# Third layer of a four-layer graph network: edges in groups of 128 instead of 256, counts as stationary operand, block sums placed by a one-hot matmul

**Trace summary.** The page is one execution under the profiler, slowest core; times in us unless marked ns, Lnnn a source line. Parts: engine busy times, 40 slices in busy tenths (PEclk is TensorE's granted clock), DMA queues, the critical chain, the costliest instruction groups (busy, mean ns, idle before and its releaser), DMA issues. The chain is left out here.

```text
span 6703.4 us, 163321 instructions
## 1 busy us (share of the span) xinstructions
PE 5671.4 (85%) x53590; PEld 4872.9 (73%) x53590; DVE 4413.1 (66%) x13861; ACT 3291.3 (49%) x9076; POOL 4340.9 (65%) x5026
## 2 busy tenths in 40 slices
PE   5999999999837777777777759999969999999995
PEld 5878888888636666677666647666558999999994
DVE  7666666666555555555555579988767777777775
ACT  4777777777636666666666635666620000000000
POOL 5777777777647777777777712222237777777773
PEclk8999999999956766766776669999979999999996
DMA  2222222222221111111111100000012222222221
GB/s 64 64 62 64 63 62 64 64 64 61 50 45 27 27 27 27 27 27 27 27 27 27 27 4 1 0 0 1 0 28 46 46 46 46 46 46 46 46 46 27
DMA packets 313542, 250.99 MB, mean 37 GB/s; under 512 B 181216, under 2 KB 207921, under 8 KB 313137
## 3 DMA queue, kind: packets, MB, share of 16 engines
q0 software_dynamic: 135168, 139.49, 12.9%
q1 hardware_dynamic: 178292, 110.49, 6.0%
HBM read 244.77 MB, written 4.86 MB: 37 GB/s over the span
## 5 line engine op out<-in xcount | busy, mean ns | idle before, releaser
L504 POOL DMA_INDIRECT xg<-table,idx x2848 | 2733.8, 960 | 991.5 <-issue 867.3
L504 POOL DMA_INDIRECT xg<-in_x,idx x1376 | 1339.5, 974 | 424.4 <-issue 417.5
L605 DVE TENSOR_SCALAR match<-tile_key 128x512 bf16<-128x512 bf16 (+1 forms) x4716 | 1297.8, 344 | 376.6 <-PE bank L625 353.9
L625 PEld LDWEIGHTS wide<-split,match 128*128 128x128 bf16 x14112 | 1159.2, 98 | 238.5 <-issue 183.6
L625 PE MATMUL wide<-split,match 128*128 128x192 bf16 x14112 | 1292.9, 246 | 0.1
L625 PE MATMUL bank<-split,match 128*128 128x192 bf16 x9408 | 901.7, 246 | 0.0
L1553 ACT ACTIVATE msg<-msg 128x512 f32<-128x512 f32 x196 | 123.6, 630 | 1527.7 <-DVE msg L1590 1527.7
L1040 PE MATMUL bank<-ident,mask 128*80 128x128 f32 x1568 | 373.1, 418 | 527.2 <-ACT mask L1113 527.2
L625 PEld LDWEIGHTS bank<-split,match 128*128 128x128 bf16 x9408 | 787.9, 98 | 0.0
L1352 ACT CAST counts<-bank 128x400 bf16<-128x400 f32 (+3 forms) x784 | 592.6, 763 | 370.0 <-PE bank L1305 369.7
L1419 POOL TENSOR_TENSOR node_sum<-node_sum,rows 128x8 f32 (+3 forms) x784 | 243.5, 311 | 747.1 <-DVE rows L1387 622.8
(11 more groups left out here) (266 smaller groups left out, 8588.6 us busy)
## 6 DMA issues: line engine op xcount, KB each, us to landing
attr<-in_edge_attr SPq DMA_DIRECT2D x196, 256.0 KB
xg<-table,idx POOLq DMA_INDIRECT x2848
xg<-in_x,idx POOLq DMA_INDIRECT x1376
src_b<-in_src_looked_up SPq DMA_DIRECT2D x49, 384.0 KB
src_b<-in_src_looked_up SPq DMA_DIRECT2D x49, 256.0 KB
attr<-in_edge_attr SPq DMA_DIRECT2D x196, 64.0 KB
idx<-in_src SPq DMA_DIRECT2D x588, 4.0 KB, 1.6
si_all<-si_row SPq DMA_DIRECT2D x1, 3136.0 KB, 11.6
```

The lines of the kernel that those rows point to most:

```text
L504: nc.gpsimd.indirect_dma_start(xg[:, r, c, 0:D + (layer == 1)], None, table[layer][:, :], bass.IndirectOffsetOnAxis(ap=idx[:, r, c:c + 1], ...
L605: last = nc.vector.tensor_scalar(self.match[:, j % 2, t - PIECES[j][0], :], self.tile_key[:, :], float(t + 1), None, ALU.is_equal)
L625: last = nc.tensor.matmul(self.at[c], self.match[:, j % 2, t - PIECES[j][0], c * P:(c + 1) * P], self.split[:, t].rearrange("p k d -> p (k ...
```

**Old kernel.**

| what | us |
|---|---|
| median of 3 runs (6705.07 to 6706.71) | 6705.22 |
| the profiled execution's own time | 6705.15 |
| its span in the trace | 6703.4 |
| TensorE matmul busy | 5671.4 (85%) |
| VectorE busy | 4413.1 (66%) |
| ScalarE busy | 3291.3 (49%) |
| GpSimd busy | 4340.9 (65%) |
| count matmuls L1305, 3136 | 601.9 |
| copies of counts L1352, 784 | 592.6 |
| one-hots of cells L1396, 1568 | 622.9 |
| one-hots of low bits L1394, 1568 | 386.8 |
| adds to node_sum L1419, 784 | 243.5 |

**Computes.**

```python
x = _layernorm(x + _L0(...)); x = _layernorm(x + _L1(...))     # layers 1 and 2
# third layer, _L2_gnn_ref(x, src, dst, 3)
h = x * where(deg_out > 0, deg_out, 1.0)[:, None] ** -0.5
agg = segment_sum(h[src], dst, num_segments=n)
prop = agg * where(deg_in > 0, deg_in, 1.0)[:, None] ** -0.5
x = _layernorm(x + prop * (1 + 1/2 + 1/3))
x = _layernorm(x + _L3(...))                                    # fourth layer
```

**Modification.** Groups have 128 edges. Segments are given as (width, groups in a block, blocks); a unit of one or two groups shares one copy by ScalarE. Counts are now the stationary operand, with up to 128 window columns of a block, and the three parts of the rows (192 columns) stream. The block's sum comes out with its window columns on the partitions; a one-hot matrix (`place`) multiplies it to columns relative to the block's lowest node, ScalarE copies that out of PSUM, and GpSimd makes one add of 128 columns a block. The groups' bases are computed by VectorE (`group_windows`) in the last four steps of the first layer; the prologue only spreads the lowest and highest node of each group. The splitting of rows in three parts moves from the third layer's start into its first block, with the casts on ScalarE. The final fold of two halves of `node_sum` becomes a plain transpose of 64 rows.

```diff
-GP = 256
-BLK = 14
-SEG_W = (8, 12, 17, 20)
-HI = NT + 1
+GP = 128
+SEGS = ((4, 32, 12), (7, 18, 22), (9, 14, 28), (11, 11, 36))
+UNIT = [2 if NT * w <= BANK else 1 for w, _, _ in SEGS]
+UNITS = [g // u for (_, g, _), u in zip(SEGS, UNIT)]
+HALF_HI = (NT + 1) // 2
...
 # TensorE, one count
-for c in range(PAIR):
-    for h in range(2):
-        last = nc.tensor.matmul(pC[b][:, h * BANK:h * BANK + HALF_HI * w], lo_hot[:, b, c, :],
-                                cell_hot[:, b, c, h * HALF_HI * w:(h + 1) * HALF_HI * w],
-                                start=(c == 0), stop=(c == PAIR - 1))
+cols = (NT if UNIT[s] == 2 else HALF_HI) * w
+for h in range(2):
+    last = nc.tensor.matmul(pC[b][:, h * BANK:h * BANK + cols], lo_hot[:, b, h if UNIT[s] == 2 else 0, :],
+                            cell_hot[:, b, h * cols:(h + 1) * cols], start=True, stop=True)
...
 # TensorE, mixing of a block
-if j < NT:
-    nc.tensor.matmul(pB[par][:, 0:BLK * w], split[:, t, 0:2, :], cols, ...)
-else:
-    nc.tensor.matmul(pB[par][at:at + D, 0:BLK * w], split[:, t, 2, :], cols, ...)
+for t in tiles:
+    last = nc.tensor.matmul(pB[par][:, 0:3 * D], counts[:, par, t, :], split[:, t].rearrange("p k d -> p (k d)"),
+                            start=(t == 0), stop=(t == NT - 1))
+def put(k, par):
+    nc.tensor.matmul(pP[par], sum_cols[:, par, :], place[:, par, :], start=True, stop=True).then_inc(g_placed, 1)
...
 # VectorE, result of a block
-nc.vector.tensor_copy(block_sum[:, par, 0:BLK * w], pB[par][:, 0:BLK * w]).then_inc(g_out, 1)
+nc.vector.tensor_scalar(place[:, par, :], iota0[:, :], round_rel[:, par:par + 1], None, ALU.is_equal)
+nc.vector.tensor_reduce(sum_cols[:, par, 0:D], pB[par][:, 0:3 * D].rearrange("p (k d) -> p d k", k=3), AX,
+                        ALU.add).then_inc(g_out, 1)
...
 # ScalarE
+def take(k, par):
+    nc.scalar.copy(block_sum[:, par, :], pP[par][0:D, :]).then_inc(g_block, 1)
...
 # GpSimd
-for g in range(BLK):
-    to = node_sum[:, bass.ds(held[g], w)]
-    nc.gpsimd.tensor_tensor(to, to, block_sum[:, par, g * w:(g + 1) * w], ALU.add).then_inc(g_added, 1)
+to = node_sum[0:D, bass.ds(held[0], P)]
+nc.gpsimd.tensor_tensor(to, to, block_sum[:, par, :], ALU.add).then_inc(g_added, 1)
...
 # VectorE, last four steps of the first layer
+if not ahead(i):
+    group_windows(of_groups, r)
...
 # TensorE, after the third layer
-last = nc.tensor.matmul(bank[j % 2][:, (t - t0) * D:(t - t0 + 1) * D], node_sum[:, t * P:(t + 1) * P], fold[:, :], ...)
+transposes(pe, D, 7, s_turn, s_used)
```

More of the change, by code:

```diff
@@ L104, in over_blocks @@
 def over_blocks(eng, block_step):
[L106 to L110, removed]
-        if s == 0:
[L112 to L116, removed]
+    for s, (_, _, count) in enumerate(SEGS):
+        before = s - 1 if s else None
+        block_step(s, 0, 0, before, before)
+        block_step(s, 1, 1, s, before)
+        if s == 0:
+            block_step(s, 2, 0, s, s)
+            block_step(s, 3, 1, s, s)
+        with eng.Fori(2 if s == 0 else 1, count // 2) as j:
+            block_step(s, 2 * j, 0, s, s)
+            block_step(s, 2 * j + 1, 1, s, s)
 class Chain:
@@ L157, in build_program @@
         src_hi = sb("src_hi", [P, G * C])
[L158 to L161, removed]
+        from_base = sb("from_base", [P, G * C])
+        low_g = sb("low_g", [Q, PER_Q])
+        high_g = sb("high_g", [Q, PER_Q])
+        rel = sb("rel", [P, NB])
+        low_block = sb("low_block", [P, NB])
+        start_b = sb("start_b", [1, NB], i32)
         cells = sb("cells", [P, CELLS], f16)
[L163 removed]
         in_deg = sb("in_deg", [P, NT])
@@ L174, in build_program @@
         stat = sb("stat", [P, 8, NT])
+        base_g, dst_g = (rows[:, 1].rearrange("p t d -> p (t d)")[:, k * NG:(k + 1) * NG] for k in range(2))
+        high_row = sb("high_row", [1, NG])
         WeBD = sb("WeBD", [P, P])
@@ L208, in build_program @@
             diag = sb("diag", [Q, 2, Q], f32, ps)
+            diag_g = sb("diag_g", [Q, 2, PER_Q, Q], f32, ps)
+            s_diag_g, s_spread, s_taken = (sem(n, ps) for n in ("s_diag_g", "s_spread", "s_taken"))
+            low_banks = [bank[j][:, 0:4 * Q] for j in range(4)]
+            high_banks = [wide[0:1, 0:4 * Q], wide[0:1, BANK:BANK + 4 * Q]]
             span = sb("span", [1, 2], f32, ps)
             steps = sb("steps", [1, P], f32, ps)
[L211 to L216, removed]
             s_idx, s_zero, s_w, s_iota, s_v = (sem(n, ps) for n in ("s_idx", "s_zero", "s_w", "s_iota", "s_v"))
@@ L291, in _ @@
                     by_group = byrow[0][:, :].rearrange("q (b e) -> q b e", b=PER_Q)
[L292 to L312, removed]
+                    nc.vector.tensor_reduce(low_g[:, :], by_group, AX, ALU.min)
+                    chain.then(nc.vector.tensor_reduce(high_g[:, :], by_group, AX, ALU.max))
+                    eye = ident[0:Q, 0:Q].unsqueeze(1).to_broadcast([Q, PER_Q, Q])
+                    for k, ends in enumerate((low_g, high_g)):
+                        last = nc.vector.tensor_tensor(diag_g[:, k], eye, ends[:, :].unsqueeze(2).to_broadcast([Q, PER_Q, Q]), ALU.mult)
+                    last.then_inc(s_diag_g, 1)
                     dve.wait_ge(s_row1, 1)
@@ L322, in _, with take_group @@
                     chain.then(nc.vector.tensor_copy(passes[0:1, 0:1], span[0:1, 1:2]))
+                    def take_group(to, from_, j):
+                        return nc.vector.tensor_copy(to.rearrange("p (q b) -> p b q", b=PER_Q)[:, 4 * j:4 * j + 4, :],
+                                                     from_.rearrange("p (b q) -> p b q", b=4))
+                    dve.wait_ge(s_spread, 1)
+                    for j in range(2):
+                        last = take_group(high_row[0:1, :], high_banks[j], j)
+                    last.then_inc(s_taken, 1)
+                    for j in range(4):
+                        take_group(base_g, low_banks[j], j)
+                    dve.wait_ge(s_spread, 2)
+                    for j in range(2):
+                        take_group(high_row[0:1, :], high_banks[j], 2 + j)
                     dve.wait_ge(s_w, S_W_ALL)
@@ L346, in _ @@
                         nc.vector.memset(start_i[0:1, k, lag + G:G + 2 * RING], 0)
-                    dve.wait_ge(s_base, 2)
+                    dve.wait_ge(s_base, 1)
                     dve.wait_ge(s_kept, 16)
[L349 to L353, removed]
                     for b in range(2):
@@ L412, in _ @@
                     last.then_inc(s_base, 1)
-                    pe.wait_ge(s_endsg, 1)
+                    pe.wait_ge(s_diag_g, 1)
                     pe.wait_ge(s_kept, 16)
[L415 to L418, removed]
+                    for j in range(4):
+                        nc.tensor.matmul(low_banks[j], ones[0:Q, :], diag_g[:, 0, 4 * j:4 * j + 4, :].rearrange("q b e -> q (b e)"), start=True, stop=True)
+                    for j in range(4):
+                        if j == 2:
+                            pe.wait_ge(s_taken, 1)
+                        last = nc.tensor.matmul(high_banks[j % 2], ones[0:Q, 0:1], diag_g[:, 1, 4 * j:4 * j + 4, :].rearrange("q b e -> q (b e)"),
                                                 start=True, stop=True)
[L420 to L423, removed]
+                        if j % 2:
+                            last.then_inc(s_spread, 1)
         npasses = nc.values_load(passes[0:1, 0:1], min_val=1, max_val=PASSES_MAX)
-        npasses_g = nc.values_load(passes[0:1, 1:2], min_val=1, max_val=GPASSES_MAX)
         S = {n: sem(n) for n in (
@@ L1281, in build_program @@
             key = sb("key", [P, G * C + COLS], f32, ls)
-            off = rows[:, 0].rearrange("p (k t) d -> p k (t d)", k=1).rearrange("p k (h x) -> p (k h) x", h=2)
+            off = sb("off", [P, 2, max(g * n for _, g, n in SEGS)], f32, ls)
             split = sb("split2", [P, NT, 3, D], bf16, ls)
@@ new lines, in put, with block_step @@
+                        def put(k, par):
+                            pe.wait_ge(g_out, k + 1)
+                            need(pe, g_block, k - 1)
+                            nc.tensor.matmul(pP[par], sum_cols[:, par, :], place[:, par, :], start=True, stop=True).then_inc(g_placed, 1)
+                        def block_step(s, j, par, s1, s2):
+                            k, unit, units = FIRST_BLOCK[s] + j, unit_of(s, j), UNITS[s]
+                            for u in range(units):
+                                count(unit + u, (units * par + u) % 2, s)
+                                if u and s1 is not None:
+                                    if u == 1:
+                                        if s == 0 and isinstance(k, int) and k == 1:
+                                            pe.wait_ge(g_cast, 6)
+                                        pe.wait_ge(g_kept, unit)
@@ L1335, in block_step @@
                                         need(pe, g_out, k - 2)
-                                    mix(k - 1, 1 - par, w1, slots[g - 1])
-                        pe.wait_ge(g_split, 5)
```

(105 more changed lines are left out.)

202 lines of the change are left out of this document (118 added, 84 removed).

**Effect.** Run time went down by 2.7%.

The kernel takes 6525.18 us, median of 4 runs (6522.24 to 6527.81), against 6705.22 before (4 runs): a ratio of 0.973, 95% interval 0.9718 to 0.9742, so about 180 us less. The profiled execution's span is 6524.0 us, 179.4 less than before. One pass over the list was enough, as before: 4802 mixing matmuls are 98 blocks of 49.

The account below looks back on a forecast made before the run. The prediction took the third layer's segments as bound by VectorE, then TensorE: 760 us, plus 40 for waits and 20 for start and tail, 820 against 975. With 15 us back and 10 lost outside, 160 less: 6545 us, range 6490 to 6620.

Parts of the forecast that it names:

- The wide segments before were bound by TensorE, the narrow ones by VectorE: Third layer before the change: TensorE, busy 250 of 250 us, bounds its wide-window end; VectorE bounds its narrow-window start.
- VectorE needs 144, 172, 185 and 207 us after: Third layer's four segments: one-hots at 0.34 to 0.43 us a chunk, plus about 1 us a block.
- its allowance: Third layer: 20 us for the start (low clock, subtractions in the first block) and the tail, beside 40 us for waits.
- TensorE needs 83, 152, 194 and 250 us: Third layer's four segments: about 15,600 columns a block at about 2.25 columns a nanosecond, 6.9 us a block.
- ScalarE needs up to 245 us in the last segment, by 0.62 us a copy: Third layer's last segment: copies of 550 columns take about 0.62 us each, so ScalarE needs up to 245 us.
- The three engines lie close, so 40 us for waits and 20 for start and tail; 820 us in all: Third layer: 760 us of engine work plus 40 and 20 us makes 820 us, 155 less than before.
- the 760 of the engines' work: Third layer's four segments: the later engine in each gives 144, 172, 194 and 250, or 760 us.
- Outside the layer 15 us back and 10 us lost: Fold's end and prologue give back perhaps 15 us; windows computed in the first layer's last steps take perhaps 10.
- The granted clock could fall to its lower level in the whole layer, giving 7030 us: Third layer, way to a slower kernel: 1.52 million columns take about 1300 us, kernel about 7030; chance of slower 0.06.

**Why the prediction was right.**

The time forecast was 6545 us with a range of 6490 to 6620, and the chip gave 6525. The main cause of the 180 us is in the four segments of the third layer, one for each window width, 925 us before and 804 after. It is no single part of the change. With groups of 128 edges but the old loops around them (counts streaming in the mixing, one copy and one add a group) the segments took 963 us and the kernel 6733; with all of the new loops on the old groups of 256 they took 948 us. Each part alone makes the segments longer, and together they save 121 us. Small groups halve the columns that TensorE counts (1.12 to 0.60 million by the code): issuing the count matmuls twice brought the segments to 994 us. They become an advantage only where units (the groups that share a buffer and a copy), slots (the mixing between two counts) and results are cut so that the other engines keep up: one group to a unit and a copy instead of two cost 85 us. The other 74 us between the old loops on small groups (963) and single copies in the new loops (889) belong to the turned mixing (counts stationary, rows streaming), its even slots, larger blocks and the one placed add, which were not tried apart. 28 of them lie in the first segment (201 and 173 us), where with the old loops the trace shows GpSimd's 14 adds a block setting the pace: two blocks took 15.2 to 15.4 us where they had taken some 12.6 before VectorE had to wait for adds, up to 2.0 us at a time.

Point by point:

- *The wide segments before were bound by TensorE, the narrow ones by VectorE.* This held for the widest two, TensorE busy 256.7 of 258.3 and 297.3 of 297.4 us, and for the narrowest, VectorE 162.3 of 169.0. At width 12 neither was full, TensorE 193.1 and VectorE 184.2 of 200.9.
- *VectorE needs 144, 172, 185 and 207 us after* (the first sums to 143 by its own 0.34 us a group). It set the first two segments, at 152.5 and 175.6 us. The first holds the 7 us of subtractions that the forecast had put in its allowance.
- *TensorE needs 83, 152, 194 and 250 us.* It set the last segment at 266.5 us: halving ScalarE's copies left it at 266, and taking a third of the mixing's columns away shortened it by 14 us. In the third, 209.5 us, the same removal saved 17. The step is right in kind and short by 16 us in each. What it left out is seen once a block in the last segment, 36 blocks long: 0.25 us for the two matmuls that place the sum, and a wait of 0.27 us for ScalarE's copy at the first counts, 9 and 10 us in all.
- *ScalarE needs up to 245 us in the last segment, by 0.62 us a copy.* Mis-sized, but without effect: the copy of 550 columns takes 0.67 us and starts every 0.64, so 254 us plus the placed sums, right behind TensorE. With the mixing lightened it became the limit at 252 us.
- *The three engines lie close, so 40 us for waits and 20 for start and tail; 820 us in all.* The layer took 817, against 975. The sum fits in part by luck: the segments took 44 us more than the 760 of the engines' work, but 32 of these are TensorE's term being too small in the last two and 7 are the subtractions, which belong to the start; start and tail outside the segments took 13.
- *Outside the layer 15 us back and 10 us lost.* The loss was 9.0 us in the first layer, in whose last steps the windows are computed. The gain was mis-sized: the shorter prologue gave 8.3 and the transposes 15.0, 23 together.
- *The granted clock could fall to its lower level in the whole layer, giving 7030 us.* It did not: it stood at that level for the first segment's start, where TensorE was busy 3 to 4 of 12 us, which makes 0.91 there, and at 0.99 to 1.00 in the other segments.

The forecast 160 us miss about 20 of the 180. Eight of those are the larger gain of the prologue and transposes, three lie in the layer itself and one in the first layer's last steps. Another 8 lie in the part behind, with the fourth layer, whose code is unchanged. From its first copy to its last sum of messages that layer takes 1647 us in the trace before and 1636 after, but also 1647 with the counts issued twice and 1635 to 1638 in the other five experiments. In the two executions with 1647 us VectorE waits 13.0 us for gathered rows, in three waits, in the others 3 to 6 us, in one. So no changed code of the layer makes this difference. Since the repeated runs of the kernel before lie within 2 us of each other and those after within 6, it seems to go with the kernel and not with the execution; why was not tried.

What the forecast did not see, though its sum came out, is that the two halves of the change depend on each other. Small groups under the old loops were expected at about 835 us, before they ran, and the chip gave 963. The forecast's sum takes the largest of TensorE's, VectorE's and ScalarE's work. It leaves out an engine, GpSimd, whose adds and the pauses ahead of them take about 7.7 us a block there, some 216 us for the first segment's 28. And it leaves out the time that short units with two buffers lose between engines: in the other three segments, 762 us, VectorE waited 97 us at the two slots of each block that hold 24 or 25 mixing matmuls. For the new loops an allowance of 40 us fitted, with the luck told above; for the old ones on small groups the expected 835 us were 128 short.

The mixing's rate can be held against a page. In this trace 49 matmuls of 192 columns, each with its own weight load, took 4.22 us with the last one's 0.25 us in it, 82.8 ns apart; with 128 columns, in the run without the third part, 49 took 2.91 us, 56 ns apart. The Trainium skill, "TensorE: Matmul & The Clock Gate", section "Back-to-back issue gap", gives N/2.4 + 2.5 ns for an isolated matmul at full clock, 82.5 and 55.8 ns, and about 81 ns at 128 columns for a stream of weight loads and matmuls. The streams here keep to the isolated gap.

**What to carry to other kernels.**

When a pipeline over several engines is cut finer, work out each engine's time for one unit and count the handshakes of it too: here groups half as large cost 38 us in the old loops, with a copy and an add for each, and gained 121 us in new loops with one add a block and, in three of four segments, two groups to a copy. Count every engine, also one that was idle most of the time: GpSimd's adds had been off the path at 256 edges a group and set the pace of the narrowest windows at 128. Before saying which of two engines near 95% is the limit, lighten one of them: with only half of each copy made, ScalarE's busy time in the last segment fell by 86 us without moving the end. A gain of an engine's columns is worth only as much as the next engine allows, here 14 us in the last segment for a third of the mixing's columns, before ScalarE became the limit.

**What the runs showed of the hardware.**

ScalarE's copies from PSUM with bf16 output took longer in this case where the innermost runs of the output, one window long, have odd length. Those with even runs lie on one line: 200 columns 326 ns (runs of 4), 392 columns 485 (98 runs of 4), 400 columns 493, 600 columns 660, 1000 columns 993, about 160 ns and 0.83 ns a column. With runs of 7, 9, 11 and 17 they lie above it: 686 columns 847 ns (98 runs, line 731), 882 columns 1011 (98 runs, line 895), and with 50 runs 350 columns 509 to 521 (line 451), 450 columns 594 to 598 (line 534), 550 columns 664 to 671 (line 618), 850 columns 907 (line 868). That is 0.8 to 1.4 ns more for each run. It was read from the traces and not isolated, since width and block layout change with it. The Trainium skill, "ScalarE: Activation LUTs", section "What ACT_TABLE_LOAD costs", gives 186 ns and 0.833 ns an element for an activation with immediate scale and bias; the slope agrees, the even copies here are some 25 ns shorter, and the odd ones do not lie on such a line.

Matmuls with 64 stationary columns that go by turns to the lower and the upper half of the output's partitions, as those of the third part in the kernel before, lie half as far apart as full ones: 0.061 us with 280 streamed columns, against 0.12 with 128 stationary columns.

In one place a trace shows TensorE's granted clock fall behind an idle stretch. With small groups in the old loops TensorE ran nothing from 4055 to 4056 us of the span; the clock was 1.00 before, 0.50 from 4056 to 4062 us, with TensorE busy again throughout from 4057 us on, and 1.00 from 4063 us.
